# A new order of every engine's work in a pipelined attention and expert kernel

## The diff under test

The five `step` functions get a new order. TensorE now projects the next batch's context keys (`kx`) behind the third turn of probabilities and their latent half (`kl`) behind the next first scores; the attention output is projected (`y`) and the first values product is issued ahead of the turn of the router's input (`fT`). VectorE, ScalarE, GpSimd and the DMA queue of SyncE follow in a matching order. The three `ps_u` banks are dealt out anew: `vx` shares bank 0 with `kx`, `pref` goes to bank 2. The cosine product of the keys reads PSUM in place of the copy in SBUF. Token numbers and places (`tokid`, `placei`) have two columns used in turn, with a semaphore each. Two steps more are unrolled ahead of the loop.

```diff
-    LOOP_FROM, LOOP_TO = 5, 13
+    LOOP_FROM, LOOP_TO = 7, 13
...
-        placei = sb("placei", [P, 1], I32)
-        tokid = sb("tokid", [P, 1], I32)
+        placei = sb("placei", [P, 2], I32)
+        tokid = sb("tokid", [P, 2], I32)
...
-        ids_scattered = sem("ids_scattered")
+        ids_scattered = [sem(f"ids_scattered{i}") for i in range(2)]
...
-            ("kx", 0, PJ, kx_copied, 1, 1),
-            ("kl", 1, PJ, kl_split, 1, 1),
-            ("pref", 0, RT + 1, place_seq, PL_N, 1),
-            ("vx", 2, PJ, vx_split, 1, 1),
-            ("vl", 1, PJ, vl_split, 1, 1),
-            ("aT", 0, WR, aT_split, 1, 1),
-            ("lnT", 2, L, lnT_split, 1, 1),
-            ("q", 1, PJ, q_split, 1, 1),
-            ("fT", 2, RT, fT_copied, 1, 1),
-            ("y", 0, WR, x1_ready, 1, 1),
-            ("aff", 2, RT, route_seq, RO_N, 2),
+            ("vx", 0, PJ, ((vx_split, 1, 1),)),
+            ("pref", 2, RT + 1, ((place_seq, PL_N, 1),)),
+            ("vl", 1, PJ, ((vl_split, 1, 1),)),
+            ("aT", 0, WR, ((aT_split, 1, 1),)),
+            ("lnT", 2, L, ((lnT_split, 1, 1),)),
+            ("q", 1, PJ, ((q_split, 1, 1),)),
+            ("y", 0, WR, ((x1_ready, 1, 1),)),
+            ("fT", 2, RT, ((fT_copied, 1, 1),)),
+            ("kx", 0, PJ - 1, ((kx_cos, 1, 1),)),
+            ("aff", 2, RT, ((route_seq, RO_N, 2),)),
+            ("kl", 1, PJ - 1, ((kl_split, 1, 1),)),
...
             def step(st):
                 if st.s == B + 1:
                     load_tile_constants()
-                before = st.behind()
-                store_record(before)
-                swap_keys(st)
-                load_inputs(st)
+                after = st.ahead()
+                load_weights(st, 0)
                 load_x1(st)
-                load_weights(st, 0)
                 load_weights(st, 1)
+                store_record(st)
+                swap_keys(after)
+                load_inputs(after)
...
-                        act.wait_ge(kx_cos, st.n(PJ + 1))
...
             def step(st):
-                if st.s == 0:
-                    aw_high_half(2)
-                    aw_high_half(3)
-                before = st.behind()
-                exp_pair(st, 0)
-                k_copy(st)
-                k_latent_high(st)
-                probs_high(before, 3)
-                exp_pair(st, 1)
-                v_high(st, 0)
-                w_group(before, 1)
-                exp_pair(st, 2)
+                after = st.ahead()
                 v_high(st, 1)
                 attn_high(st)
                 probs_high(st, 0)
                 norm_affine(st)
                 norm_high(st)
+                if st.first(L):
+                    aw_high_half(2)
+                    aw_high_half(3)
                 probs_high(st, 1)
                 q_high_half(st)
+                exp_pair(st, 3)
                 f_copy(st)
-                exp_pair(st, 3)
                 w_group(st, 0)
+                probs_high(st, 2)
+                k_copy(after)
                 alpha_tanh(st)
-                probs_high(st, 2)
+                exp_pair(after, 0)
+                k_latent_high(after)
+                probs_high(st, 3)
+                exp_pair(after, 1)
+                v_high(after, 0)
+                w_group(st, 1)
+                exp_pair(after, 2)
...
+            def next_tokens(st):
+                if st.has(SC + 1):
+                    par = st.par(SC)
+                    if st.has(SC + 2):
+                        wait_alone(pool, ids_scattered[par], st.n(SC + 2, 16, ring=2))
+                        wait_alone(pool, tok_next, st.n(SC + 2))
+                    pool.tensor_tensor(tokid[:, par:par + 1], tokid[:, 1 - par:2 - par], tokstep[:, :], ALU.add)\
+                        .then_inc(tok_next, 1)
             def scatter_ids(st):
...
-                if st.it is None and st.s - SC == 0:
+                par = st.par(SC)
+                if st.first(SC):
...
-                    wait_alone(pool, ids_scattered, st.n(SC + 1, 16))
-                    pool.tensor_tensor(tokid[:, :], tokid[:, :], tokstep[:, :], ALU.add).then_inc(tok_next, 1)
...
-                pool.indirect_dma_start(ids_dram, bass.IndirectOffsetOnAxis(ap=placei[:, 0:1], axis=0),
-                                        tokid[:, :], None).then_inc(ids_scattered, 16)
+                pool.indirect_dma_start(ids_dram, bass.IndirectOffsetOnAxis(ap=placei[:, par:par + 1], axis=0),
+                                        tokid[:, par:par + 1], None).then_inc(ids_scattered[par], 16)
...
             def clear_records():
...
             def step(st):
-                if st.s == B + SC:
-                    clear_records()
                 before, after = st.behind(), st.ahead()
-                norm_inputs(st)
                 f2(st)
                 rope(st)
                 k_context_high(st)
                 w_scale(before, 1)
+                w_low(before, 1)
+                next_tokens(st)
                 scatter_ids(st)
-                w_low(before, 1)
                 w_scale(st, 0)
                 norm_scales(after)
                 w_low(st, 0)
+                norm_inputs(after)
             pipeline(pool, step)
-
+            clear_records()
             pool.wait_ge(tile_seq, TILE_N)
-            pool.wait_ge(ids_scattered, 16 * B)
+            for i in range(2):
+                pool.wait_ge(ids_scattered[i], 16 * (B // 2))
             pool.indirect_dma_start(ids_t, None, ids_dram.rearrange("(r c) o -> r (c o)", c=P),
                                     bass.IndirectOffsetOnAxis(ap=tile_r[0:NT, 0:1], axis=0)).then_inc(ids_in, 16)
...
-                    dve.tensor_tensor(k_cos[:, :, :], k_raw, cos_t[:, :].unsqueeze(1).broadcast_to([P, NB, P]), ALU.mult)\
+                    dve.tensor_tensor(k_cos[:, :, :], blocks(bank("kx")), cos_t[:, :].unsqueeze(1).broadcast_to([P, NB, P]), ALU.mult)\
...
             def place_row(st):
...
-                    if st.has(RT + 1):
-                        dve.wait_ge(ids_scattered, st.n(RT + 1, 16))
-                    dve.tensor_scalar(placei[:, :], idx8[:, 0:1], float(REGION), rank, ALU.mult, ALU.add)\
+                    par = st.par(RT)
+                    if st.has(RT + 2):
+                        dve.wait_ge(ids_scattered[par], st.n(RT + 2, 16, ring=2))
+                    dve.tensor_scalar(placei[:, par:par + 1], idx8[:, 0:1], float(REGION), rank, ALU.mult, ALU.add)\
...
...
             def step(st):
-                if st.s == -1:
+                after = st.ahead()
+                v_low(st, 1)
+                attn_low(st)
+                row_max(st, 3)
+                probs_low(st, 0)
+                k_context_low(st)
+                if st.first(L):
                     first_weights()
-                if st.s == 0:
+                norm_low(st)
+                residual(st)
+                probs_low(st, 1)
+                q_low(st)
+                x1_stats_of(st)
+                input_stats(st)
+                route_max(st)
+                x1_moments(st)
+                row_max(after, 0)
+                route_index(st)
+                input_moments(st)
+                alpha(st)
+                probs_low(st, 2)
+                k_cosine(after)
+                if after.first(PJ):
                     aw_low(2)
                     aw_low(3)
-                before, after = st.behind(), st.ahead()
-                k_cosine(st)
-                row_max(st, 1)
-                probs_low(before, 3)
-                row_sums(st)
-                place_rank(before)
-                k_latent_low(st)
-                attn_norm(st)
-                row_max(st, 2)
-                v_low(st, 0)
-                k_sine(st)
-                v_low(st, 1)
-                place_row(before)
-                attn_low(st)
-                input_stats(st)
-                probs_low(st, 0)
-                row_max(st, 3)
-                norm_low(st)
-                k_context_low(st)
-                q_low(st)
-                probs_low(st, 1)
-                residual(st)
-                route_max(st)
-                route_index(st)
-                x1_stats_of(st)
-                input_moments(st)
-                x1_moments(st)
-                row_max(after, 0)
-                alpha(st)
-                probs_low(st, 2)
+                row_sums(after)
+                row_max(after, 1)
+                probs_low(st, 3)
+                k_latent_low(after)
                 route_count(st)
+                attn_norm(after)
+                row_max(after, 2)
+                place_rank(st)
+                v_low(after, 0)
+                k_sine(after)
+                place_row(st)
...
-                    _, bk, lag, evac, per, last = UNITS[i]
+                    _, bk, lag, evacs = UNITS[i]
...
-                        pe.wait_ge(evac, st.base.n(lag + off, per, last))
+                        for evac, per, last in evacs:
```

(30 more changed lines are left out.)

## The program it belongs to

```python
x = x + xattn(ctx_1024, layernorm(x))      # x, ctx_1024: (16, 128, 256)
x = x + ffn(layernorm(x))

# xattn: latents are the layer-normed x
xn, ln = layer_norm(ctx, gamma_x, beta_x), layer_norm(latents, gamma_l, beta_l)
q = ln @ Wq                                 # 8 heads of 64, scaled by 1/8
k_x, v_x = split(xn @ Wkv); k_l, v_l = split(ln @ Wkv)
k_x = k_x * cos + rotate_half(k_x) * sin
attn = softmax(q @ concat(k_x, k_l).T)
out = (attn @ concat(v_x, v_l)) @ Wo

# ffn
eid = argmax(x @ centroids.T)
alpha = sigmoid(sum(x * centroids[eid]))
h = relu((norm(x) * ln_g[eid] + ln_b[eid]) @ w1[eid] + b1[eid])
out = x + alpha * (h @ w2[eid] + b2[eid])
```

## The kernel as it stood

| quantity | value |
|---|---|
| median of three runs | 484.21 us |
| profiled execution: its own time, its span | 483.75 us, 481.9 us |
| busy share PE, DVE, POOL, ACT | 85%, 74%, 57%, 54% |
| attention stage: first and last cosine product of the keys (line 844) | 17.2 us, 270.6 us |
| chain of waits from about 337 us on | feed-forward stage, TensorE nearly without a gap |

### Its profile

The page is one execution under the profiler, slowest core; times in us unless marked ns, Lnnn a source line. Parts: engine busy times, 40 slices in busy tenths (PEclk is TensorE's granted clock), DMA queues, the critical chain, the costliest instruction groups (busy, mean ns, idle before and its releaser), DMA issues. The chain is left out here.

```text
span 481.9 us, 14583 instructions
## 1 busy us (share of the span) xinstructions
PE 407.5 (85%) x4980; PEld 333.9 (69%) x4981; DVE 355.3 (74%) x826; ACT 261.4 (54%) x636; POOL 276.9 (57%) x326
## 2 busy tenths in 40 slices
PE   5887898888889879888988976417899999999993
PEld 2556676667768757776775664216899999999992
DVE  3666979998987797898889795252677777777771
ACT  3675876877988787788788665100222222222220
POOL 4567567668778868877886687334033333333211
PEclk8897989999999999999999998555899999999997
DMA  7331332352254235225433421106676665664420
GB/s 248 102 124 57 122 110 85 98 151 81 88 162 129 83 115 143 93 91 163 117 99 94 123 66 51 49 22 196 237 258 223 237 223 219 230 233 191 189 106 0
DMA packets 35847, 65.14 MB, mean 135 GB/s; under 512 B 6031, under 2 KB 21717, under 8 KB 35808
## 3 DMA queue, kind: packets, MB, share of 16 engines
q1 hardware_dynamic: 32128, 58.19, 36.6%
q0 software_dynamic: 3488, 6.36, 4.7%
q10 hardware_dynamic: 192, 0.08, 0.1%
HBM read 31.73 MB, written 7.33 MB: 81 GB/s over the span
## 5 line engine op out<-in xcount | busy, mean ns | idle before, releaser
L493 ACT ACTIVATE probs<-ps_s,small 128x256 f32<-128x256 f32 x128 | 59.5, 471 | 25.4 <-DVE small L826 24.0
L615 ACT ACTIVATE vh<-k_cos 128x512 f16<-128x512 f32 x23 | 14.5, 630 | 88.3 <-DVE k_cos L1095 88.3
L1401 PE MATMUL ps_u<-w2h,vh 128*128 x184 | 50.4, 274 | 0.0
L1401 PE MATMUL ps_u<-w2l,vh 128*128 x184 | 50.2, 273 | 0.0
L1401 PE MATMUL ps_u<-w2h,vl 128*128 x184 | 50.2, 273 | 0.0
L826 DVE TENSOR_REDUCE small<-ps_s 128x2 f32<-128x512 f32 x64 | 43.7, 683 | 6.1 <-PE ps_s L1197 5.0
L791 DVE SCALAR_TENSOR_TENSOR pTl<-ps_t,pTh 128x512 f16<-128x512 f32 x64 | 43.5, 680 | 0.2 <-ACT pTh L485 0.2
L677 POOL TENSOR_TENSOR k_cos<-k_cos,awl 128x512 f32<-128x512 f32 x16 | 20.3, 1269 | 39.3 <-DVE awl L850 39.3
L1207 PE MATMUL ps_t<-ident,probs 128*128 128x128 f32 x256 | 41.2, 285 | 0.0
L485 ACT ACTIVATE pTh<-ps_t 128x512 f16<-128x512 f32 x64 | 38.0, 598 | 1.3 <-PE ps_t L1207 0.3
L844 DVE TENSOR_TENSOR k_cos<-awh,cos_t 128x512 f32<-128x512 f32 x16 | 19.8, 1235 | 24.8 <-ACT awh L485 23.6
(11 more groups left out here) (192 smaller groups left out, 1536.0 us busy)
## 6 DMA issues: line engine op xcount, KB each, us to landing
stage<-in_L_ffn_w_dram SPq DMA_DIRECT2D x32, 512.0 KB, 4.2
kT<-w1h SPq DMA_DIRECT2D x12, 512.0 KB, 3.1
kT<-w1l SPq DMA_DIRECT2D x12, 512.0 KB, 3.8
awh<-w1h SPq DMA_DIRECT2D x11, 512.0 KB, 3.0
awl<-w1l SPq DMA_DIRECT2D x11, 512.0 KB, 3.7
rec_dram<-rec SPq DMA_DIRECT2D x16, 258.0 KB, 5.2
awl<-awh SPq DMA_DIRECT2D x64, 64.0 KB, 2.4
xc<-in_ctx_dram SPq DMA_DIRECT2D x16, 128.0 KB, 2.3
```

What stands on the lines that cost most here:

```text
L493: ins = act.activation(probs[j % 2][:, i, :], ps_s[:, i, 0:2 * P], ACT.Exp, bias=nmax[j % 2][:, i:i + 1], accum_out=rsum[st.par(AT)][:, h: ...
L1401: ins = pe.matmul(ps_u[par][:, 0:D], hid[a][par][:, f, :], (w2h, w2l)[b][:, e, f * D:(f + 1) * D], start=False, stop=((f, a, b) == split[-1]))
```

## A guess before measuring

No single engine was taken to bound the attention stage; waits made by the fixed order were to shrink. 13.5 us from the steps and 3.3 us at the end, together 16.8 us, gave 467 us, 455 to 481 in 8 of 10 cases.

## On the chip

New time over old: 0.9655, so faster.

The changed kernel takes 469.25 us (median of four runs, 464.31 to 470.63) beside 483.91 us for the kernel before: a ratio of 0.9655, 95% interval 0.9552 to 0.9759. The profiled execution took 470.0 us, with a span of 468.2 us.

The account below looks back on a forecast made before the run.

Parts of the forecast that it names:

- A step would be 0.9 us shorter throughout: Attention stage: fewer waits from the fixed order would save 0.9 us a step, 13.5 us over 15 steps.
- The two waits that the change went at: TensorE's wait to turn the router's input (1.46 us each step) and VectorE's for ScalarE's key copy (1.45 us) would go.
- Some waits will come back elsewhere: Attention steps: some removed waits would return in other places, one reason the gain was put at 0.9 us a step.
- nearly the whole gap closes: Attention steps: if nearly all of the 1.8 us a step that TensorE waits went, the time would be about 455 us.
- The end of the stage: Last place and token number wait for the scatter before; two buffers would take some 3.3 us off that chain.
- The strongest way to slower: Key projection waits for the residual addition in VectorE's queue: each step grows about 1 us, time about 496 us.

## Looking back

### Why the time came out near the forecast, and by another way

**The main cause.** The kernel became faster through the new order of the work, ahead of the fourth batch's attention output; the steady part gained nothing. The order and the banks (with the longer unrolled part and one added wait, of which below), the cosine product and the token buffers as before, took 468.93 us beside 481.73 us, a ratio of 0.9743, where the whole change has 0.9655. That is 12.8 us. The run shows the whole of it, and its division in two parts is read from the traces. One part is idle time in the first steps. Set against a kernel in which only the cosine product was changed, the order reaches the fourth batch's attention output 7.05 us sooner, both at full clock from 15 us on. Some 2.4 of these 7.05 us are there when TensorE begins to turn the first inputs (8.14 us in place of 10.51). They come mostly from one line that neither the printed diff nor the forecast names, a wait of VectorE for GpSimd's first normalisation (`dve.wait_ge(xn_ready, 1)`): its second operation takes 0.55 us with it and took 2.55 us beside VectorE's work on the weights without it. Behind that, the first scores product waited for the low half of the queries (6.0 us in three steps), since TensorE had little else in those steps; now the projection of the next batch's context keys stands between as well, and no such wait is left. The other part is the cosine product on VectorE. Before, seven of its sixteen instances took 0.88 to 2.54 us in place of 0.69, together 8.7 us, when they met a GpSimd operation on the weights. Reading PSUM alone cures this and has a ratio of 0.9892 (475.36 beside 481.73 us); the new order cures it too, since the product then falls elsewhere. The two cures overlap and do not add.

**A step would be 0.9 us shorter throughout, 13.5 us in all: wrong.** This was the forecast's main term. In the profiled executions a steady step took 17.15 us after and 17.00 us before. That the total was met is luck: the first steps gave more than 0.9 us each. From the first to the fourth batch's attention output it was 8.7 us in three steps, and 6.6 us had been gained ahead of the first. The working also took a step from one pair of cosine products, 16.66 us apart; by the mean of 17.00 us TensorE was busy for 15.1 us of a step and not 14.8.

**The two waits that the change went at would go: right.** The turn of the router's input waited 14.6 us from 100 to 300 us before and 2.8 us from 100 to 290 us after; the wait for ScalarE's copy of the keys (14.5 us) is not listed there any more. The forecast's 1.46 and 1.45 us "each step" are the means of the ten waits listed; spread over the twelve steps of that window they are 1.2 us.

**"Some waits will come back elsewhere": right, and more than was allowed for.** The DMAs that swap the key halves are issued behind the store of the routed record, and that store waits for a product at the end of VectorE's step. The keys, now projected earlier, were ready 2 us before the swaps went out (204.56 and 206.55 us in the step that was followed). The last of them landed 5.0 us after its issue, and VectorE waited for them, 7.9 us in eight steps, with all that stood behind in its queue. With the two exchanged in SyncE's order the kernel took 452.81 us beside 481.88 us (0.9414), a steady step fell to 16.05 us, and TensorE was busy for 154 of 160 us. So the gain that the sum expected of the steady part was there, and this queue order held it back. The forecast had put about 455 us to the case that nearly the whole gap closes.

**The end of the stage would give 3.3 us through the two columns: mis-sized, it gave nothing.** The kernel before with the columns and the longer unrolled part alone had a ratio of 1.0001 (0.9965 to 1.0038). From the last residual addition the last place does come 2.5 us sooner (8.96 us behind it in place of 11.41), but the last scatter, issued while the one before it is still under way, takes 7.83 us to land against 4.96 us. The sum left the landing as it was. In the changed kernel the way from the last attention output to the gather even grew from 25.46 to 26.94 us, with a landing of 7.11 us and a wait of 6.56 us for the load of the last residual rows (4.35 us before).

**A step in the reading that was missed.** The forecast spoke of the cosine product's wait and not of its duration. The page had a mean of 1235 ns for it, and the same form of product with the sine took 682 ns. That difference is 8.8 us over sixteen instances, and with the product reading PSUM alone the median fell by 6.4 us.

**The strongest way to slower did not come.** The forecast feared that the key projection would wait for the residual addition and cost 1 us a step. No such wait is listed in the steady part; the projections wait there for VectorE's low halves of the values (7.0 us) and of the attention output (2.3 us), which stand behind the late sine product.

**The clock.** TensorE's clock was at 0.82 from 30 to 45 us in the profiled execution of before and full after the change. With useless matmuls in the three early waits of the kernel before the clock was full too, and the ratio was 0.9987 (0.9952 to 1.0021). The clock goes with the waits and does not by itself carry the gain.

Two things stay open. What the added wait of VectorE and the order are worth without each other was not tried. And the whole change is 0.9% below the order alone, but the intervals (0.9552 to 0.9759, 0.9690 to 0.9795) overlap, and the profiled executions have the opposite sign (468.2 and 464.2 us). What the cosine product and the columns add beside the new order isn't settled.

### What to carry to other kernels

When the engines' orders are changed, follow also the queue that issues the DMAs: a transfer that becomes ready sooner gains nothing if it stands behind one that waits for the end of another engine's step. Mark one operation per batch and compare its starts step by step; a gain that a sum spreads over all steps can lie in the first few. And compare the mean duration of a group with its shortest instance before its waits: here a group whose mean was 1.8 times its shortest held time that another engine took. Last, read a reordering's diff for single lines that are no reordering, such as an added wait: they can be part of the gain.

### What the runs showed of the hardware

A VectorE product with two SBUF operands did not share time with GpSimd's 128x1024 operation on the weights, it waited for it: 2.54 us in place of 0.69, ending 0.55 us after GpSimd's. With one operand from PSUM it took 0.69 us in every one of sixteen instances, seven of them begun inside that operation. The other way round, GpSimd's normalisation of 128x256, 0.55 us alone, took 2.55 us beside VectorE's two operations on the weights. The Trainium skill, page "SBUF — State Buffer", section "SBUF: two separate sides", calls the port pair that the two engines share "an exclusive lock, not a bandwidth split"; these traces agree. Not every GpSimd operation held it: beside GpSimd's operation of 128x4, which lasts 1.05 us, the product with two SBUF operands kept its 0.69 us.

The collisions did not vanish with the change, they moved. Groups of VectorE in the changed kernel (count, busy us, mean ns, idle before):

```profile
L864 DVE TENSOR_TENSOR kT<-k_cos,kT 128x512 f16<-128x512 f32 x16 | 18.9, 1183 | 0.5 <-POOL kT L681 0.5
...
L942 DVE TENSOR_SCALAR oneh<-basee,idx 128x8 f16<-128x8 f32 x16 | 13.2, 822 | 0.0
...
L852 DVE TENSOR_TENSOR k_cos<-ps_u,cos_t 128x512 f32<-128x512 f32 x16 | 10.9, 679 | 1.3 <-ACT awh L485 1.3
```

The cosine product fell from 19.8 to 10.9 us, and a comparison of eight columns (128x8) rose from 4.9 to 13.2 us (304 to 822 ns). Alone it takes 0.22 us; in the new order twelve of its sixteen instances begin while GpSimd works on the weights and take 0.70 to 1.36 us. From 92 to 252 us the comparison takes 7.2 us more and the low half of the keys 3.7 us more, against 4.4 us less for the cosine product. That is most of why VectorE was busier in that window with no more work.

Of the last two indirect scatters of 128 token numbers, the second took 6.57 to 7.83 us to land with the first still under way (four kernels with two columns), and 4.92 to 5.17 us where it was issued after the first had landed (four kernels with one). The one before it, with none under way, took 5.76 to 6.53 us in the latter, so not all of the difference need come from the overlap.

The key swaps landed 5.04 us after their last issue with a store of 258 KB to HBM issued 0.65 us ahead of the first of them, and their median was 2.4 us in the kernel before, where the store was issued 1.5 us ahead of them. The Trainium skill, page "DMA: Bandwidth & Descriptors", section "Queues, rings and completion order", says that a transfer's semaphore increment lands only after every earlier write of the same DMA engine. That would give such a delay; no run here separates it from the traffic of the other loads, since with the swaps ahead of the store both the issue and the order changed. And one swap still took 6.10 us to land there, with no store issued ahead of it in that step.
